# Second layers of a node MLP computed during the edge sums, and the last edge chunks loaded over 128 partitions

**Profiler page.** The page is one execution under the profiler, slowest core; times in us unless marked ns, Lnnn a source line. Parts: engine busy times, 40 slices in busy tenths (PEclk is TensorE's granted clock), DMA queues, the critical chain, the costliest instruction groups (busy, mean ns, idle before and its releaser), DMA issues.

```text
span 711.0 us, 12605 instructions
## 1 busy us (share of the span) xinstructions
PE 617.0 (87%) x3481; PEld 364.8 (51%) x3481; DVE 397.7 (56%) x1103; ACT 287.5 (40%) x422; POOL 241.6 (34%) x310
## 2 busy tenths in 40 slices
PE   5767777878787876779999979999999999799997
PEld 2455555555333332335666644444444443588886
DVE  6644444454555543343454488888888888422221
ACT  4244444544111100003333235455455455487773
POOL 3122222121000000002355546666666666154442
PEclk9899999999999988999999999999999999899999
DMA  8999999999999999971100003433333333112221
GB/s 300 343 400 397 401 398 403 382 382 384 387 386 387 387 238 227 233 177 43 37 7 0 0 30 74 75 60 73 72 62 73 74 62 71 30 59 75 84 78 65
DMA packets 111549, 131.80 MB, mean 185 GB/s; under 512 B 56860, under 2 KB 71154, under 8 KB 111526
## 3 DMA queue, kind: packets, MB, share of 16 engines
q1 hardware_dynamic: 110709, 131.26, 59.1%
q10 hardware_dynamic: 816, 0.26, 0.2%
HBM read 112.26 MB, written 6.40 MB: 167 GB/s over the span
## 4 chain that ended last, share of the span: by engine, by line
PE 54%; DMA 35%; DVE 5%; issue 3%; DVEq 1%; SPq 1%; POOL 0%; POOLq 0%
DMA x_sb<-x_in 19%; DMA ring_mem<-edge_attr_in 16%; PE ps L1485 12%; PE ps L1397 12%; PE ps L1414 11%; PE ps L1318 6%; PE ps L1328 5%; PE ps L1232 3%; PE ps L1197 2%; PE ps L1390 2%; DVE big L924 2%; PE ps L1460 0%; DVEq L912 0%; DVE bn L1003 0%; DVE x_sb L998 0%
## 5 line engine op out<-in xcount | busy, mean ns | idle before, releaser
L1197 PE MATMUL ps<-ring_mem,side 128*32 128x256 f32 (+1 forms) x1596 | 110.0, 402 | 71.7 <-DMA ring_mem<-edge_attr_in 71.5
L924 DVE TENSOR_TENSOR big<-big,ps 128x64 f32 x319 | 70.7, 221 | 93.3 <-PE ps L1226 43.5
L1197 PEld LDWEIGHTS ps<-ring_mem,side 128*32 128x32 f32 (+1 forms) x1596 | 49.6, 113 | 116.5 <-DMA ring_mem<-edge_attr_in 54.2
L675 ACT ACTIVATE side<-ps 128x512 f32<-128x512 f32 (+1 forms) x50 | 25.6, 512 | 197.8 <-PE ps L1197 197.8
L1397 PE MATMUL ps<-ring_mem,xn 128*128 128x512 f32 x196 | 93.3, 599 | 0.9 <-DVE ring_mem L1079 0.7
L1414 PE MATMUL ps<-side,ring_mem 128*128 128x512 f32 x196 | 92.4, 594 | 1.6 <-ACT ring_mem L729 1.6
L1485 PE MATMUL ps<-side,ring_mem 128*128 128x256 f32 x360 | 77.9, 379 | 0.0
L618 POOL TENSOR_TENSOR ring_mem<-ring_mem 128x512 f32<-128x512 f32 x49 | 67.3, 1373 | 30.6 <-DVE ring_mem L1079 30.0
L1485 PEld LDWEIGHTS ps<-side,ring_mem 128*128 128x128 f32 x360 | 68.4, 190 | 9.3
L744 ACT ACTIVATE ring_mem<-ring_mem 128x512 f32<-128x512 f32 x49 | 30.9, 630 | 90.3 <-POOL ring_mem L610 90.3
L792 ACT ACTIVATE ring_mem<-big 128x1024 uint16 (+1 forms) x45 | 60.7, 1357 | 15.6 <-PE ps L1485 15.6
(11 more groups left out here) (135 smaller groups left out, 819.3 us busy)
## 6 DMA issues: line engine op xcount, KB each, us to landing
ring_mem<-edge_attr_in SPq DMA_DIRECT2D x84, 1024.0 KB, 8.8
ring_mem<-edge_attr_in SPq DMA_DIRECT2D x15, 896.0 KB, 14.6
x_sb<-x_in SPq DMA_DIRECT2D x24, 256.0 KB, 5.7
result<-ring_mem SPq DMA_DIRECT2D x24, 256.0 KB, 2.2
big<-side SPq DMA_TRANSPOSE x49, 3.1
side<-L_gnn_W_in SPq DMA_DIRECT2D x2, 256.0 KB, 10.1
ring_mem<-L_ffn_W_x_in SPq DMA_DIRECT2D x2, 256.0 KB, 4.9
ring_mem<-L_ffn_W_out_in SPq DMA_DIRECT2D x1, 512.0 KB, 3.9
```

The lines of the kernel that those rows point to most:

```text
L924: dve.tensor_tensor(win, win, found[:, :, q * WINDOW:(q + 1) * WINDOW], ALU.add).then_inc(groups_added, 1)
L1197: return mm(ps[q * WINDOW:(q + 1) * WINDOW, SUM_BANKS[h], col:col + F], lhsT=hot[0:parts, h * 2 + j, t, :], rhs=ring8[0:parts, h * 2 + j, ...
```

**Starting point.**

| | before |
|---|---|
| time, median of 3 runs (lowest to highest) | 705.51 us (704.74 to 706.91) |
| the profiled execution's own time, its span | 712.76 us, 711.0 us |
| PE busy (share of span) | 617.0 us (87%) |
| DVE, ACT, POOL busy | 397.7, 287.5, 241.6 us |
| edge loads | 84 of 1,024 KB, 15 of 896 KB, and the tail |
| chain of waits, by engine | PE 54%, DMA 35%, DVE 5%, issue 3% |

**Task.**

```python
aggr = segment_sum(edge_attr, dst)              # 100000x256 -> nodes
h = relu(concat([layernorm(x), aggr]) @ W1 + b1)
h = relu(h @ W2 + b2)
x = x + h @ W3 + b3
x = x + slice_attention(layernorm(x))           # 8 heads, 64 slices, 64 wide
```

**Change tried.** The MLP's hidden values are kept in `agg` itself (`hid = agg`), in place of `h1_t` and `h2_t`. From trip 15 on, each trip also computes the second layer of the group of four tiles whose first layer was completed one trip earlier: ScalarE's two ReLUs and TensorE's second layer go into the trip. Ten second layers are thus in the edge stage and three (the last one of a single tile) after it. Third layers then follow one another, into two alternating pairs of banks; the single tile comes before the last two groups. GpSimd adds b3 to x in the "x" trips rather than after the last chunk. The chunks of 896 edges are loaded by one DMA for each group, over 128 partitions (256 KB; the 16 extra partitions are not read), in place of one DMA for the chunk over 112 partitions.

```diff
-        h1_t = part(0, 1024).rearrange("p (m n) -> p m n", m=KF)
-        h2_t = part(1024, 1024).rearrange("p (m n) -> p m n", m=KF)
+        hid = agg
...
+            def load_chunk(c, s, groups, parts, done):
...
+                for g in range(groups):
+                    e0 = c * LAST_EDGES + (E_LAST - FOURS * LAST_EDGES + g * LAST_GROUP)
+                    sp.dma_start(ring[:, s, g].rearrange("p k f -> p (k f)"),
+                                 edges[bass.ds(e0, P * ROWS_PER_PART), :].rearrange("(p k) f -> p (k f)", p=P)
+                                 ).then_inc(done, 16)
...
             with pool.Fori(1, X_PAIRS) as i:
                 ln_pair(i, 2)
+                add_b3(i - 1, 2)
...
+            def relu_one(i, cols):
+                act.wait_ge(h1e_added, i * 2 + 3)
+                act.activation(hid[:, :, bass.ds(i * 4 * P, cols)], h1x[:, :, bass.ds(i * 4 * P, cols)],
+                               ACT.Relu).then_inc(h1_ready, 1)
+
+            def relu_two(i, cols, halves):
+                act.wait_ge(l2_psum, i + 1)
+                for m in range(KF):
+                    act.activation(hid[:, m, bass.ds(i * 4 * P, cols)], halves[m], ACT.Relu,
+                                   bias=b2_sb[:, m:m + 1]).then_inc(h2_ready, 1)
...
+                elif h == 1:
+                    relu_one(i - H1E_TRIP, 4 * P)
+                    if what == "h2":
+                        relu_two(i - (H1E_TRIP + 1), 4 * P, [ps[:, 4 + m, :] for m in range(KF)])
...
+            def second_layer(i, m, to, cols):
+                for k in range(KF):
+                    last = mm(to, lhsT=w2_sb[:, k, m * P:(m + 1) * P], rhs=hid[:, k, bass.ds(i * 4 * P, cols)],
+                              start=(k == 0), stop=(k == KF - 1))
+                return last
...
                     first_layer_edges(i - H1E_TRIP, h).then_inc(h1e_psum, 1)
+                    if what == "h2":
+                        if h == 0:
+                            pe.wait_ge(w2_in, 16)
+                            pe.wait_ge(h1_ready, i - H1E_TRIP)
+                        pe.wait_ge(h2_ready, (i - H1E_TRIP) * 2 + (H2_CREDIT - 3 + h))
+                        last = second_layer(i - (H1E_TRIP + 1), h, ps[:, 4 + h, :], 4 * P)
+                        if h == KF - 1:
+                            last.then_inc(l2_psum, 1)
                 turn(b, h, groups)
...
+            layer2(MLP_CHUNKS - 2, 4 * P, [ps[:, m, :] for m in range(KF)])
...
+            full_layer3(0, 0)
+            pe.wait_ge(h1e_added, 2 * MLP_CHUNKS + 1)
+            full_layer3(1, 1)
             fold_transposes()
...
+            layer2(MLP_CHUNKS - 1, 4 * P, [ps[:, m, :] for m in range(KF)])
+            full_layer3(2, 0)
+            full_layer3(3, 1)
             fold_weights()
...
+            full_layer3(4, 0)
+            full_layer3(5, 1)
             fold_biases()
...
+            for i in range(6, MLP_CHUNKS - 2):
+                full_layer3(i, i % 2)
```

More of the change, by code:

```diff
@@ L33 @@
 H1E_BANKS = (6, 7)
+L3_BANKS = (4, 6)
 M_BANKS = (4, 6, 5, 7)
@@ L46 @@
 H1E_TILES = 11
+H2_TILES = H1E_TILES - 1
+H2_CREDIT = 2
 def past(t, n):
@@ L79, in run_batches @@
     trip(X_TRIPS, 4, P, "x")
-    with eng.Fori(H1E_TRIP, FOURS // UNROLL) as i:
-        trip(i, 4, P, "h1")
+    trip(H1E_TRIP, 4, P, "h1")
+    with eng.Fori(H1E_TRIP + 1, FOURS // UNROLL) as i:
+        trip(i, 4, P, "h2")
     with eng.Fori(FOURS // UNROLL, H1E_TRIP + H1E_TILES - 1) as i:
-        trip(i, 4, LAST_P, "h1")
-    trip(H1E_TRIP + H1E_TILES - 1, 4, LAST_P, "h1")
+        trip(i, 4, LAST_P, "h2")
+    trip(H1E_TRIP + H1E_TILES - 1, 4, LAST_P, "h2")
 def run_steps(eng, step, total, peel_front, loop_trips):
@@ L116, in build @@
     LAST_GROUP = LAST_P * ROWS_PER_PART
+    LOADED = 16 * CHUNK_GROUPS
     E_LAST = FOURS * CHUNK_EDGES
@@ L315, in build @@
         gen_h1 = sem("gen_h1")
-        far_done = sem("far_done")
+        gen_relu = sem("gen_relu")
+        gen_l2 = sem("gen_l2")
+        gen_h2 = sem("gen_h2")
         wx_in = sem("wx_in")
@@ L371, in _ @@
         def _(sp):
-            def chunk_rows(c, groups, parts):
+            def load_chunk(c, s, groups, parts, done):
                 if parts == P:
                     rows = edges[bass.ds(c * CHUNK_EDGES, CHUNK_EDGES), :]
[L377 to L382, removed]
+                    sp.dma_start(ring8[:, s].rearrange("p (g k) f -> p g (k f)", g=groups),
+                                 rows.rearrange("(g p k) f -> p g (k f)", g=groups, p=P)).then_inc(done, 16)
+                    return
+                for g in range(groups):
[3 more added lines that the diff above has]
+                                 ).then_inc(done, 16)
             sp.dma_start(dst_one[0:TWOS, :], dst[0:TWOS * CHUNK_EDGES].rearrange("(c e) -> c e", e=CHUNK_EDGES)
@@ L401, in tail_chunk @@
                 whole = E_TAIL + TAIL_WHOLE * LAST_GROUP
-                sp.dma_start(ring[0:LAST_P, s, 0:TAIL_WHOLE].rearrange("p g k f -> p g (k f)"),
-                             edges[E_TAIL:whole, :].rearrange("(g p k) f -> p g (k f)", p=LAST_P,
-                                                              k=ROWS_PER_PART)).then_inc(done, 16)
+                for g in range(TAIL_WHOLE):
+                    e0 = E_TAIL + g * LAST_GROUP
+                    sp.dma_start(ring[:, s, g].rearrange("p k f -> p (k f)"),
+                                 edges[e0:e0 + P * ROWS_PER_PART, :].rearrange("(p k) f -> p (k f)", p=P)
+                                 ).then_inc(done, 16)
                 sp.dma_start(ring[0:TAIL_PARTS, s, TAIL_WHOLE].rearrange("p k f -> p (k f)"),
@@ L413, in batch @@
                     if before(c, FULL_CHUNKS):
-                        sp.dma_start(slot(s, groups, parts), chunk_rows(c, groups, parts)).then_inc(edge_in[s], 16)
+                        load_chunk(c, s, groups, parts, edge_in[s])
                     else:
@@ L453, in reload @@
                 sp.wait_ge(gen_group, c + 1)
-                sp.dma_start(slot(0, groups, parts), chunk_rows(c, groups, parts)).then_inc(gen_e_in, 16)
+                load_chunk(c, 0, groups, parts, gen_e_in)
                 if parts == P:
@@ L561, in ln_pair, with add_b3 @@
                 pool.tensor_tensor(shift1[:, 0:n], shift1[:, 0:n], rstd1[:, 0:n], ALU.mult).then_inc(rstd1_ready, 1)
+            def add_b3(i, n):
+                pool.wait_ge(xn1_ready, i * 2 + n)
+                pool.tensor_tensor(tiles_of(i * 2, n), tiles_of(i * 2, n),
+                                   b3_bc.unsqueeze(1).broadcast_to([P, n, F]), ALU.add).then_inc(xb3_ready, 1)
             ln_pair(0, 2)
+            pool.wait_ge(b3_in, 16)
             with pool.Fori(1, X_PAIRS) as i:
                 ln_pair(i, 2)
+                add_b3(i - 1, 2)
@@ L567, in _ @@
             ln_pair(X_PAIRS, 1)
+            add_b3(X_PAIRS - 1, 2)
+            add_b3(X_PAIRS, 1)
             pool.wait_ge(win_psum, CHUNKS)
             pool.memset(blk_s, 0.0).then_inc(blk_clear, 1)
[L571 to L589, removed]
+            def rstd_chunk(step, i, n, seen):
+                if past(step, 1):
+                    pool.wait_ge(rstd2_ready, step)
+                rstd(mv4[:, 0:n, 1], rstd2[:, bass.ds(i * 4, n)], n, mv2_ready, seen, var2_ready, rstd2_ready, step + 1)
@@ L590, in _ @@
+            for i in range(3):
+                rstd_chunk(i, i, 4, i * 4 + 4)
             pool.wait_ge(fold_t, 1)
             pool.memset(wqkv, 0.0).then_inc(late_clear, 1)
[L592 to L601, removed]
+            with pool.Fori(3, MLP_CHUNKS - 2) as i:
+                rstd_chunk(i, i, 4, i * 4 + 4)
@@ L688, in _ @@
             run_batches(act, evacuate)
[L690 to L702, removed]
@@ L720, in _ @@
[L720 to L724, removed]
+            with act.If(far_reg[0] > 0):
+                with act.Fori(0, H1E_TILES) as i:
+                    act.wait_ge(gen_h1, i + 2)
+                    act.activation(hid[:, :, bass.ds(i * 4 * P, 4 * P)], h1x[:, :, bass.ds(i * 4 * P, 4 * P)],
+                                   ACT.Relu).then_inc(gen_relu, 1)
+                act.wait_ge(gen_relu, H1E_TILES)
+                act.drain().then_inc(gen_h2, 1)
+                with act.Fori(0, H2_TILES) as i:
+                    act.wait_ge(gen_l2, i + 1)
+                    act.activation(hid[:, 0, bass.ds(i * 4 * P, 4 * P)], ps[:, 4, :], ACT.Relu, bias=b2_sb[:, 0:1])
+                    act.activation(hid[:, 1, bass.ds(i * 4 * P, 4 * P)], ps[:, 5, :], ACT.Relu,
+                                   bias=b2_sb[:, 1:2]).then_inc(gen_h2, 1)
@@ new lines, in _ @@
+            relu_two(MLP_CHUNKS - 2, 4 * P, [ps[:, m, :] for m in range(KF)])
+            relu_one(MLP_CHUNKS - 1, 4 * P)
+            relu_one(MLP_CHUNKS, P)
+            act.wait_ge(fold_t, 1)
+            for k in range(KF):
+                act.activation(wx_t[:, k].rearrange("p j n -> p (j n)"), ps[:, 2 + k, :], ACT.Copy).then_inc(wx_ready, 1)
```

(82 more changed lines are left out.)

79 lines of the change are left out of this document (31 added, 48 removed).

**Effect.** The edit saved 3.3% of the run time.

The changed kernel takes 682.63 us (median of 10 runs, 680.22 to 687.53) against 706.22 us for the kernel before (10 runs, 704.41 to 719.9). The ratio is 0.9667, 95% interval 0.9632 to 0.9702: faster by 21 to 26 us. The prediction was 669 us with a range of 661 to 679; the measured time lies above that range.

What follows compares the result with a forecast made beforehand. Loads were taken to pace the edge sums, TensorE the MLP stage, then with VectorE; 705.5 - 34 (MLP stage) - 3 (edge stage: 13 gained, 10 lost), rounded to 669 us, 8 times in 10 between 661 and 679.

Steps and rivals of the forecast that it cites:

- The MLP stage: After the edge stage: ten second layers leave, 34 us of TensorE, so the first bias-add comes some 34 us earlier.
- The full-rate trips: Edge stage, full chunks: twelve batches become TensorE's, an estimated 6.3 us for 5.4, 10 us lost.
- The last chunks: End of edge stage: eight batches load at about 387 GB/s over 128 partitions, 6.3 us for 7.9, 13 us gained.
- The way to end slower: Edge stage: quarter loads near 230 GB/s, 9 us lost; full-rate batches 8 us by handshakes, 31 lost; about 711 us.
- Bias and inner layers off the path: ScalarE and GpSimd have room for the inner layers and the bias, which costs nothing on the path.

**Why the prediction was right in its direction and wrong in its size.**

The change made the kernel 23.6 us faster (706.22 to 682.63 us, ratio 0.9667); the forecast was 669 us, 37 us faster. The cause of the gain is moving the second layers: ten of them left the MLP stage, where TensorE had been running back to back, and the stage became 30.7 us shorter. With the old loads put back, so that only this part of the change is left, the kernel takes 682.4 us against 710.3 us for the kernel before on the same chip, the whole gain. What fell short is the edge stage that took them in. It was forecast to end 3 us earlier, and in the traces it ended 4.2 us later (at 326.35 us for 322.13).

In what follows, two chunks of edges make a batch and two batches a trip of the loop; the first trips load full chunks of 1,024 KB ("full-rate"), the last ones the smaller chunks of 896 edges.

**The MLP stage: right.** Forecast was that the first bias-add of the softmax stage comes 34 us earlier, counted from the end of the edge stage. On that count it takes 64.4 us (326.35 to 390.73 us) for 96.8 (322.13 to 418.88), 32.4 us less. Counted from the moment when ScalarE copies out the last edge sums, which puts the last half of a moved second layer (1.7 us) on this side, it is 68.4 us for 99.1, so 30.7 less. This is the firmest number of the study: the four traces without the moved layers have 99.1 us, and the four with them 68.4 to 69.5. The forecast had VectorE's groups 3.55 us apart. Most are 3.5 to 3.6 apart; three are 3.7 to 4.0, because the next residual waits for GpSimd's first step behind the statistics. These three explain 0.8 of the 1.6 us missing.

**The full-rate trips: right in kind, for a reason that was not in the forecast.** Forecast was that twelve batches go from the loads' 5.4 us to 6.3 us of TensorE's work, 10 us lost. In the stretch measured, ten of twelve batches carry moved work; they take 65.7 us for 54.2, so 6.6 us each and 11.5 us lost. TensorE's work is less than was assumed, 5.93 us a batch with the moved half of a second layer in it. The rest is a wait: the first layer in the first batch of each trip needs VectorE's window adds of the batch before. VectorE starts these when TensorE has turned the sums and ends them 1.1 us after TensorE is through with its next window sums, and TensorE stands idle for 1.34 us. In the changed kernel that idle time adds up to 13.4 us. The wait is older than the change: it was 4.6 us in the first trace of the kernel before and 12.9 us in a second, and in the first TensorE waited 29.0 us for loads in the same trips. With nothing changed but the order, the second layer ahead of the first in that batch, the idle time is 0.0 us, the stretch takes 70.0 us for 76.5 and the last batches 54.6 for 61.6, and the kernel 672.8 us. So the wait cost about 10 us of the end time, and without it the result would have been within the forecast range. It is the main cause of the shortfall that the change itself contains. That the 6.3 us a batch came as near as it did is in part luck: the work was put 0.4 us too high, and the wait of 0.7 us a batch was left out.

**The last chunks: the step that failed.** Forecast was that the loads over 128 partitions turn 7.9 us a batch into TensorE's 6.3, 13 us gained. In the end time they gained nothing: the changed kernel with its old loads put back takes 682.4 us, and its last nine batches 61.6 us, the same as with the new loads. Two things were wrong in the term. First, 7.9 us a batch came from a single profiled run, which had taken 712.8 us where the median was 705.5, and in which the last nine batches took 71.3 us. In a second trace of the unchanged kernel they took 62.9 us, 7.0 us a batch, the same DMAs moving 246 to 269 GB/s and not 221 to 233. Second, TensorE's 6.64 us a batch with its wait then hides what is left. Against the second trace the changed kernel gains 1.3 us in this stretch and not 13. What was right in the term is the rate: with the loads alone changed, the new ones moved 344 to 387 GB/s.

The gain of the new loads is real where something can use it. Alone, in the kernel before, they take it from 710.3 to 695.6 us. With the wait for VectorE out of the way, they are worth 3.6 us in the medians (676.4 to 672.8 us, with overlapping intervals, so not shown by the times alone) and 3.8 us in the stretch concerned (58.4 to 54.6 us). In the change as made, they and the moved layers reach for the same slack.

**The sum.** The forecast took its terms from the trace of a run of 712.8 us and subtracted them from a median of 705.5. Between the two traces the time fell by 31.7 us (712.76 to 681.05), so only 5 us of the 37 are missing there. The MLP stage is 1.6 us short, and the edge stage 7.2: 1.5 in the full-rate trips, about 3 in the last batches, 1.7 for the half of a second layer behind the last edge sums, and 0.7 ahead of trip 14. Against that stand 3.6 us gained after the first bias-add, which were not forecast and go with the granted clock (0.91 in the trace of before around the end of the softmax stage, 1.00 in the other). The other 8 us of the miss are the difference of these two runs to the medians. Against the second trace of before, a run of 711 us, the sum comes out otherwise: the last batches gain 1.3 us for 13, and the full-rate trips lose 7.7 for 10. Which stretch makes a run of the kernel before take 706 us and another 712 stays open; its 14 runs beside the experiments spread from 706 to 715 us.

**The way to end slower did not come.** It had the new loads at 230 GB/s and full-rate batches of 8 us. The new loads moved 288 to 337 GB/s in the changed kernel while TensorE set the pace, and 344 to 387 without the moved layers. Waits between engines did stretch the batches, but by 0.7 us averaged over a trip.

**Bias and inner layers off the path: right.** Forecast was that ScalarE and GpSimd have room for the moved ReLUs and for adding b3 earlier. GpSimd's busy time is about the same, 243.9 us for 241.6, ScalarE has 0% of the chain of waits, and the stretches up to trip 14, in which b3 is now added, end within a microsecond of each other (183.5 and 184.2 us).

**What to carry to other kernels.**

When work is moved into a stage that is bound by loads, do not fill it up by busy time alone: go through the order of the instructions, ask which wait between engines was hidden behind the load and comes out once the engine is the pace, and put the moved work in front of that wait and not behind it. Here the same operations in another order were worth 10 us. And take the rate of a transfer from more than one run before it carries a term of the sum, and subtract terms from the time of the run that they were read in; where two parts of a change use the same slack, their gains do not add (new loads 14.6 us alone, nothing in company).

**What the runs showed of the hardware that was not expected.**

- The same DMAs of 896 KB over 112 partitions, on the same engines, moved 221 to 233 GB/s in one trace of the kernel before, 246 to 269 in another, 257 to 287 in the changed kernel with its old loads and 276 to 296 in the one with the second layer first, at DMA shares of 1.03 to 1.08. The median time from issue to landing was 14.6, 12.0, 8.3 and 8.7 us. Why is open.
- In the kernel before, four DMAs of 224 KB over 112 partitions moved 280 to 306 GB/s where one of 896 KB moved 221 to 269, and the time fell from 710.3 to 700.6 us. In the changed kernels single DMAs of 896 KB reached 296 GB/s, so a gain by splitting is shown for the kernel before alone. Over 128 partitions, four DMAs of 256 KB moved 344 to 387, and one of 1,024 KB 387: more than any trace has over 112 partitions.
- The granted clock of TensorE in the last chunks (windows of 10 us from 250 to 310 us) was 0.78 to 1.00 in the kernel before, where TensorE waited for loads between batches, and 1.00 in the changed kernel, where it was busy 8.65 us or more of each 10; that is a mixture of 1.2 and 2.4 GHz in the first and 2.4 GHz throughout in the second. The same 104 matmuls of the edge half of the first layer took 54.6 and 57.3 us in the two traces of the kernel before and 48.0 us in the changed kernel. What that is worth in the end time is open, since TensorE waited for loads there as well.
